# A state-space layer with a ternary feed-forward: closing work between VectorE and ScalarE, and two orders in the scan

### What does this kernel compute?

```python
x = x + layernorm(mamba(layernorm(x)))        # 1024 tokens x 512, 128 heads of 64, 8 groups, chunks of 128 tokens
x = x + layernorm(ffn(layernorm(x)))

# mamba, per chunk and head
y = Y_diag + C @ state * exp(A_cumsum) + D * x
state = state * exp(A_cumsum[-1]) + B_decay.T @ x_dt
out = (rmsnorm(y) * silu(gate)) @ out_proj_w.T

# ffn
inter_q = trunc(clip(silu(gate) * up * 128, -128, 127))
down = inter_q @ w_down.T
out = trunc(clip(down * 128, -128, 127))
```

### What was edited?

In the closing stage ScalarE takes the absolute value (with the factor 128) and the sign straight from PSUM; VectorE clips once, at both bounds, after the truncation; ScalarE applies the norm as scale and shift, and GpSimd works out the shift. In the scan, in slots without a unit, GpSimd decays the state right after the mask, ahead of the sums of squares and the low parts of weights, and VectorE makes the low part of the output operand behind the gate part instead of ahead of it. In slots with a unit both orders stay.

```diff
@@ gpsimd, slot of the scan
             mask(n + 1, (c + 1) % 2, 8 * g + (8 * half + c + 1) // 2 + 1)
+        unit = c in UNIT_SLOTS and UNIT_SLOTS.index(c) < units(half, last)
+        if 0 < c < NCH - 1 and not unit:
+            decay_state(hs, c, tb)
         if not start and n <= SLOTS - NCH:
             square_sum(n - 1, (c - 1) % NCH, n <= NCH)
...
             gate_low(hs + 1, c - 2)
-        if 0 < c < NCH - 1:
-            k = 7 * hs + c
-            pool.wait_ge(sem["yoff"], k)
-            pool.wait_ge(sem["s_new"], k)
-            pool.tensor_tensor(heads(state[:, :]), heads(state[:, :]), per_head(tb[:, 3, c, :]),
-                               ALU.mult).then_inc(sem["s_dec"], 1)
+        if 0 < c < NCH - 1 and unit:
+            decay_state(hs, c, tb)
@@ vector, slot of the scan
-        if not start:
+        if not start and unit is not None:
             z_low(n - 1)
...
             gate_silu(n + XT)
+        if not start and unit is None:
+            z_low(n - 1)
@@ gpsimd, closing
             pool.tensor_tensor(rstd[:, c:c + 1], veps[:, c:c + 1], mhalf[:, c:c + 1], ALU.pow).then_inc(sem["f_rstd2"], 1)
+            pool.wait_ge(sem["f_rstd2"], c + 1)
+            pool.tensor_scalar(shift[:, 0, c:c + 1], mv[:, c, 0:1], rstd[:, c:c + 1], -1.0, ALU.mult, ALU.mult
+                               ).then_inc(sem["f_shift2"], 1)
@@ scalar, closing
+def out_norm(c):
+    act.wait_ge(sem["f_shift2"], c + 1)
+    act.activation(acc[:, c, :], acc[:, c, :], ACT.Identity, bias=shift[:, 0, c:c + 1], scale=rstd[:, c:c + 1]
+                   ).then_inc(sem["f_ln"], 1)
 for c in range(NCH):
-    act.wait_ge(sem["f_dv"], c + 1)
-    act.activation(mag[:, s], v[:, s], ACT.Abs).then_inc(sem["f_dabs"], 1)
-    act.activation(sign[:, s], v[:, s], ACT.Sign).then_inc(sem["f_dsign"], 1)
+    act.wait_ge(sem["f_down"], c + 1)
...
+    act.activation(mag[:, s], psum[:, (c + 4) % 8, :], ACT.Abs, scale=128.0).then_inc(sem["f_dabs"], 1)
...
+    act.activation(sign[:, s], psum[:, (c + 4) % 8, :], ACT.Sign).then_inc(sem["f_dsign"], 1)
+    if c:
+        out_norm(c - 1)
+out_norm(NCH - 1)
@@ vector, closing
-clip_top(0)
-clip_bottom(0)
 for c in range(NCH):
-    truncate(acc[:, c, :], slice(512 * (c % 2), 512 * (c % 2) + 512), c, "d")
-    if c:
-        norm_int8(c - 1)
-    if c + 1 < NCH:
-        clip_top(c + 1)
+    truncate(whole[:, s], s, c, "d")
     dve.wait_ge(sem["f_dq"], c + 1)
+    dve.tensor_scalar(acc[:, c, :], whole[:, s], 127.0, -128.0, ALU.min, ALU.max).then_inc(sem["f_dclip"], 1)
...
     dve.bn_stats(bn[:, c, :], acc[:, c, :]).then_inc(sem["f_stats2"], 1)
-    if c + 1 < NCH:
-        clip_bottom(c + 1)
...
-norm_int8(NCH - 1)
```

More of the change, by code:

```diff
@@ L454, in carry_wait, with decay_state @@
                 pool.sem_inc(sem["waited"], 1)
+            def decay_state(hs, c, tb):
+                pool.wait_ge(sem["yoff"], 7 * hs + c)
+                pool.wait_ge(sem["s_new"], 7 * hs + c)
+                pool.tensor_tensor(heads(state[:, :]), heads(state[:, :]), per_head(tb[:, 3, c, :]),
+                                   ALU.mult).then_inc(sem["s_dec"], 1)
             def out_scale(hs):
@@ L1301, in ffn @@
     xt_h, xt_l, bn, mv, veps, rstd, psum = (o[k] for k in ("xt_h", "xt_l", "bn", "mv", "veps", "rstd", "psum"))
-    w_unit, w_down, out, x1, main = (o[k] for k in ("w_unit", "w_down", "out", "x1", "sem"))
+    w_unit, w_down, out, x1, shift, main = (o[k] for k in ("w_unit", "w_down", "out", "x1", "shift", "sem"))
     NEXT = PRE + 10 * (GROUPS - 1) + XT
@@ L1310, in ffn @@
             "f_in0 f_in1 down0 down1 f_tanh f_gated f_v f_clip f_abs f_sign f_round f_over f_floor f_q f_dh f_dl "
-            "f_down f_dv f_dabs f_dsign f_dround f_dover f_dfloor f_dq f_stats2 f_veps2 f_rstd2 f_ln f_out stored"
+            "f_down f_dabs f_dsign f_dround f_dover f_dfloor f_dq f_dclip f_stats2 f_veps2 f_rstd2 f_shift2 f_ln f_out stored"
         ).split()
@@ L1411, in _ @@
             tiles(act, tile)
+            def out_norm(c):
+                act.wait_ge(sem["f_shift2"], c + 1)
+                act.activation(acc[:, c, :], acc[:, c, :], ACT.Identity, bias=shift[:, 0, c:c + 1], scale=rstd[:, c:c + 1]
+                               ).then_inc(sem["f_ln"], 1)
+            act.wait_ge(sem["f_q"], FT)
             for c in range(NCH):
-                act.wait_ge(sem["f_dv"], c + 1)
                 s = slice(512 * (c % 2), 512 * (c % 2) + 512)
-                act.activation(mag[:, s], v[:, s], ACT.Abs).then_inc(sem["f_dabs"], 1)
-                act.activation(sign[:, s], v[:, s], ACT.Sign).then_inc(sem["f_dsign"], 1)
+                act.wait_ge(sem["f_down"], c + 1)
+                if c >= 2:
+                    act.wait_ge(sem["f_dover"], c - 1)
+                act.activation(mag[:, s], psum[:, (c + 4) % 8, :], ACT.Abs, scale=128.0).then_inc(sem["f_dabs"], 1)
+                if c >= 2:
+                    act.wait_ge(sem["f_dq"], c - 1)
+                act.activation(sign[:, s], psum[:, (c + 4) % 8, :], ACT.Sign).then_inc(sem["f_dsign"], 1)
+                if c:
+                    out_norm(c - 1)
+            out_norm(NCH - 1)
         @block.vector
@@ L1444, in _ @@
             dve.wait_ge(sem["f_q"], FT)
-            def clip_top(c):
+            for c in range(NCH):
                 s = slice(512 * (c % 2), 512 * (c % 2) + 512)
[L1448 to L1462, removed]
-            clip_top(0)
-            clip_bottom(0)
-            for c in range(NCH):
-                truncate(acc[:, c, :], slice(512 * (c % 2), 512 * (c % 2) + 512), c, "d")
-                if c:
-                    norm_int8(c - 1)
-                if c + 1 < NCH:
-                    clip_top(c + 1)
+                truncate(whole[:, s], s, c, "d")
                 dve.wait_ge(sem["f_dq"], c + 1)
+                dve.tensor_scalar(acc[:, c, :], whole[:, s], 127.0, -128.0, ALU.min, ALU.max).then_inc(sem["f_dclip"], 1)
+                dve.wait_ge(sem["f_dclip"], c + 1)
                 dve.bn_stats(bn[:, c, :], acc[:, c, :]).then_inc(sem["f_stats2"], 1)
-                if c + 1 < NCH:
-                    clip_bottom(c + 1)
                 dve.wait_ge(sem["f_stats2"], 2 * c + 1)
```

### What does the profiler show before the change?

The page is one execution under the profiler, slowest core; times in us unless marked ns, Lnnn a source line. Parts: engine busy times, 40 slices in busy tenths (PEclk is TensorE's granted clock), DMA queues, the critical chain, the costliest instruction groups (busy, mean ns, idle before and its releaser), DMA issues. The chain is left out here.

```text
span 1853.6 us, 28577 instructions
## 1 busy us (share of the span) xinstructions
PE 1790.4 (97%) x9796; PEld 1415.6 (76%) x9796; DVE 1489.7 (80%) x2088; ACT 987.1 (53%) x2103; POOL 1253.8 (68%) x1195
## 2 busy tenths in 40 slices
PE   6999999999999999999999999999999999988996
PEld 5777777777777777777777777777777777776884
DVE  6688787887887887888788888887888878785778
ACT  5565555565555555555556565555555555543431
POOL 3766768677676767676768677676777776753433
PEclk9999999999999999999999999999999999999998
DMA  3432233232323232332323332323223323412211
GB/s 110 145 100 95 91 103 98 94 100 82 113 78 106 89 111 94 97 98 94 106 90 96 108 101 63 112 97 106 86 97 112 97 89 102 127 41 74 68 35 46
DMA packets 115167, 173.67 MB, mean 94 GB/s; under 512 B 13008, under 2 KB 76880, under 8 KB 110928
## 3 DMA queue, kind: packets, MB, share of 16 engines
q1 hardware_dynamic: 115024, 171.85, 29.4%
HBM read 166.44 MB, written 5.24 MB: 93 GB/s over the span
## 5 line engine op out<-in xcount | busy, mean ns | idle before, releaser
L635 ACT ACTIVATE abc<-abc,tabs 128x128 f32<-128x128 f32 x1024 | 312.7, 388 | 35.0 <-POOL abc L494 35.0
L819 DVE SCALAR_TENSOR_TENSOR xch<-psum,cw,xch 128x1023 f32<-128x1023 f32 x186 | 238.0, 1280 | 84.2 <-ACT xch L602 81.9
L1078 PE MATMUL psum<-xt_h,unit_wh 128*128 128x512 f32 (+1 forms) x664 | 260.8, 393 | 2.5 <-DVE xt_l L303 1.4
L1078 PE MATMUL psum<-xt_h,unit_wl 128*128 128x512 f32 (+1 forms) x664 | 258.5, 389 | 0.0
L1078 PE MATMUL psum<-xt_l,unit_wh 128*128 128x512 f32 (+1 forms) x664 | 258.3, 389 | 0.0
L494 POOL TENSOR_SCALAR_AFFINE_SELECT abc<-abc 128x1024 f32<-128x1024 f32 x128 | 173.2, 1353 | 108.6 <-DMA abc<-acs_scratch 108.5
L548 POOL TENSOR_TENSOR xdt<-xtok,tabs 128x512 f32<-128x512 f32 x128 | 194.1, 1516 | 59.4 <-ACT xtok L640 59.3
L846 DVE TENSOR_TENSOR abc<-abc,gb 128x1024 f32<-128x1024 f32 x128 | 214.8, 1678 | 23.4 <-ACT gb L643 21.0
L544 POOL TENSOR_TENSOR xdec<-xtok,tabs 128x512 f32<-128x512 f32 x112 | 138.0, 1232 | 119.3 <-ACT xtok L640 119.1
L1078 PE MATMUL psum<-out_wh,zt_h 128*128 128x512 f32 x512 | 213.9, 418 | 3.3 <-DVE zt_l L862 3.2
L1078 PE MATMUL psum<-xt_h,gate_wh 128*128 128x512 f32 x512 | 206.6, 403 | 0.0
(11 more groups left out here) (180 smaller groups left out, 4157.4 us busy)
## 6 DMA issues: line engine op xcount, KB each, us to landing
abc<-acs_scratch SPq DMA_DIRECT2D x128, 512.0 KB, 4.5
row_decay<-decay_scratch SPq DMA_DIRECT2D x224, 128.0 KB, 3.2
unit_raw<-w_unit SPq DMA_DIRECT2D x79, 256.0 KB, 2.8
raw<-w_out SPq DMA_DIRECT2D x16, 1026.0 KB, 7.6
raw<-w_gate SPq DMA_DIRECT2D x16, 1024.0 KB, 4.8
f_raw<-w_unit SPq DMA_DIRECT2D x20, 256.0 KB, 2.7
down_raw<-w_down SPq DMA_DIRECT2D x11, 256.0 KB, 3.0
acc<-x SPq DMA_DIRECT2D x2, 1024.0 KB, 6.6
```

What stands on the lines that cost most here:

```text
L635: last = act.activation(abc[c % 2][:, h, :], abc[c % 2][:, h, :], ACT.Exp, bias=tabs[half][:, 0, c, h:h + 1])
L819: dve.scalar_tensor_tensor(dst[:, j:TOK], prod[:, 0:TOK - j], w[:, 3 - j:4 - j], dst[:, j:TOK], ALU.mult, ALU.add).then_inc(sem["tap"], 1)
L1078: mm = pe.matmul(dst, a, b, start=(first and i == 0), stop=(last and i == n - 1))
```

### How fast was the old version?

| | |
|---|---|
| time, median of 3 | 1855.31 us (1854.22 to 1857.11) |
| profiled execution | 1855.33 us, span 1853.6 us |
| TensorE matmul busy | 1790.4 us, 97% |
| VectorE busy | 1489.7 us, 80% |
| GpSimd busy | 1253.8 us, 68% |
| ScalarE busy | 987.1 us, 53% |

### What happened to the run time?

The kernel now needs 1.3% more time.

| | before | after |
|---|---|---|
| time, median of 4 | 1856.21 us | 1879.46 us (1877.53 to 1880.87) |
| ratio to before | | 1.0126, 95% interval 1.0108 to 1.0143 |
| span of the profiled execution | 1853.6 us | 1879.1 us |
| start of the feed-forward block on TensorE | 1676.97 | 1704.93 |
| from there to the end | 176.6 us | 174.1 us |

The kernel became slower by 1.26%. The two traces cut the 25.5 us of span into a loss of 28.0 us before the feed-forward block begins and a gain of 2.5 us behind it (176.6 less 174.1).

The account below looks back on a forecast made before the run. TensorE, back to back, was taken to bound the main part and, replacing VectorE, the closing stage. Main part 14 + 6 less some 3, closing stage -7: +10 us, leaning a little towards less; predicted 1864 us, range 1847 to 1872.

Parts of the forecast that it names:

- The main cause: Scan, slots without a unit: decay put ahead makes the next unit's low weights about 1 us later, and TensorE with them.
- 14 us in slots 3 and 6 of second half groups: Scan: late low weights cost TensorE 1 us in two slots of each of 7 second half groups, 14 us.
- 6 us in the same slots of first half groups: Scan: 0.4 us lost in two slots of each of 8 first half groups, where the trace leaves more slack; 6 us.
- VectorE's earlier state sum brings nothing: Scan: VectorE's gain from an earlier state sum is lost, since it then waits for the next unit's products anyway.
- Gives back some 3: Scan: the gate part, now ahead of the low output half, gives back some 3 us of the 20 us loss.
- -7 us in the closing stage: Closing stage: VectorE's chunk falls from 5.38 to about 4.2 us, TensorE becomes the limit, the end comes 7 us earlier.
- -7 + 17: Whole kernel: 7 us gained in the closing stage, 17 us lost in the main part, sum +10 us.

### Why was the prediction right in its sign and wrong in its size?

Forecast were 1864 us with a range of 1847 to 1872; measured were 1879.46 against 1856.21, a loss of 23 us where about 9 were forecast (from the 1855.31 that stood in the page before). A slot below is one chunk of 128 tokens in a half group; a unit is the 128 channels that TensorE projects ahead for the next half group, in slots 0, 1, 3, 4 and 6.

**The main cause, right.** The loss comes from GpSimd decaying the state ahead of the low half of the next unit's weights. TensorE works back to back in the scan, and in the one slot of a second half group whose rows stand in the page before it began on those weights 0.09 us after they were ready; one decay takes 1.04 us. With GpSimd's order alone changed the kernel took 1874.84 us against 1854.99, and with the decay moved up but kept behind the low weights 1854.73 us. So the place in GpSimd's list, and not the early decay or what VectorE does with it, makes 20 us of loss.

**14 us in slots 3 and 6 of second half groups, right.** Measured between the diagonal matmuls of successive slots: 7.4 and 6.8 us. **6 us in the same slots of first half groups, nearly:** 1.6 and 2.8 us, with a gain of 1.2 us in one slot taken off.

**VectorE's earlier state sum brings nothing, right but for one slot.** In the kernel with the decay behind the low weights VectorE waited 38 us less for the state, and the time stayed; one wait of TensorE's for that sum, 1.2 us, went.

**"Gives back some 3", wrong, and the first step that failed.** The prediction counted VectorE's other move, the gate part ahead of the low output half, as a gain. With this move alone, and GpSimd's order as before, the kernel took 1865.69 us against 1854.99, a loss of 10.7. The gate part's wait did vanish (5.8 us of TensorE's waits before, none after), but the output projection now waits for the low half instead. The step overlooked whom the moved instruction serves: TensorE takes up the projection within a fraction of a microsecond of that half being ready (0.39 us in slot 7 of a first half group before). It also overlooked that the half now stands behind an instruction with a wait of its own. In slot 7 of the first half groups VectorE stood 0.58 us for ScalarE's tanh and TensorE then 0.76 us for the low half, which made 5.8 us over seven half groups; before, it had not waited there. Where both moves hold the same slot they hide one another: alone they cost 6.9 and 4.6 us in slot 3 of second half groups, together 7.4.

**The last half group was not counted.** It has no units, so both new orders act in all its slots; of the 28.0 us by which the feed-forward block started later, 4.5 came up there. Of these, 3.1 us lie in one stretch between slots 1 and 2 where TensorE, busy throughout, was granted a clock of 0.65 against 0.85 before. A kernel with both old orders in the scan was also granted 0.65 there and lost 3.3 us, so neither new order is needed for them; why this stretch of the lower clock is longer in some executions stays open. Which order makes the other 1.4 us was not settled: alone, GpSimd's order had added 0.8 us in that half group and VectorE's 0.9.

**-7 us in the closing stage, mis-sized.** It was 2.5 us in the trace; with the closing part alone the time was 1853.77 us against 1854.99, ratio 0.9991 (0.9976 to 1.0006). The term took the clip at 0.46 us, about its time undisturbed. It fell beside GpSimd's residual add in seven chunks of eight and took 1.37 to 1.41 us, so VectorE's chunk came to 5.08 us and VectorE stayed the limit. The prediction had about 4.2 (its terms add up to 4.1, and that is what a chunk took without the add). The trace before had shown it on a small scale: its second clip, from SBUF to SBUF too, took 0.41 and 0.43 us in the first two chunks, with GpSimd idle, and 0.51 to 0.55 in the other six, where it started beside the end of GpSimd's add (ns: least, median, most):

```profile
L1457 DVE TENSOR_SCALAR v<-v x8: 411/522/546, 1805.9 to 1843.1; 128x512 f32<-128x512 f32 x8
```

With the add left out of those seven chunks all clips took 0.43 us, and from TensorE's last matmul to the end passed 10.8 us instead of 16.2; before the change it was 18.6. Those 7.8 us are about the size forecast. The Trainium skill, "SBUF — State Buffer", section "Who interferes with whom", says that a VectorE instruction in a two-port mode and a GpSimd instruction share one pair of ports, which whichever was issued first holds for its whole length while the other stands still. The trace agrees in that the clip, started 0.42 us into the add, did not end before it; it ended 0.28 us behind it, less than its own 0.43, and no row shows that the clip is in such a mode or that it stood still.

**The sum.** Forecast were -7 + 17; the trace has -2.5 + 28.0. The 28.0 are 18.6 in slots 3 and 6 (forecast 20), 5.8 at slot 0 of second half groups (where the prediction counted a gain of some 3 for VectorE's move), 4.5 in the last half group (forecast nothing), and 0.9 gained elsewhere. The point forecast then leaned below its own sum because the slack had been seen in few slots; the slots turned out alike: slots 3 and 6 lost 0.95 to 1.12 us in every one of the seven second half groups.

### What carries over to other kernels?

When an engine's list is reordered, ask for each instruction that now comes later who waits for it and with what slack: here weights that the busiest engine took up 0.1 us after they were ready were put behind an instruction that fed an engine with time to spare. A wait table names only the wait that ended last; two delays of one stretch hide each other, so each has to be run alone (14.7 us of waits on the low weights alone, 7.7 beside the other move). And an instruction's time is that of its place: a clip of 0.43 us cost 1.40 where another engine's add ran beside it.

### What was not expected of the hardware?

VectorE's clip in the closing stage went from 0.43 to 1.40 us beside GpSimd's residual add, though the two work on different data. The add was slower too: 1.51 to 1.55 us in the seven chunks where VectorE worked beside it and 1.26 us in the last one, where VectorE was done. The clip need not be what slows it: the add began beside the end of VectorE's multiplication by the sign, and in the kernel before, where it began beside another instruction and the clip started near its end, it took 1.26 to 1.30 us. No run tells the two apart.
